# A recurrence with attention and two expert mixtures: expert mixture in the two banks of the values, scores in banks of their own, tanh router, and a new table of places

### Which function is being tuned?

```python
# 1. gated recurrence over T = 256 steps
z = sigmoid(x_t @ W_z + h @ U_z + cond @ C_z + b_z)
r = sigmoid(x_t @ W_r + h @ U_r + cond @ C_r + b_r)
hh = tanh(x_t @ W + (r * h) @ U + cond @ C + b)
h = (1 - z) * h + z * hh
# 2. running mean over t of all h, added to x
x1 = x + mean_{s<=t}(h_s)
# 3. mixture of 8 experts and a shared one, top 2 by sigmoid scores + bias
s = sigmoid([x1, cond] @ router_W); gates = top2(s + bias) -> s / sum
x2 = (silu(x1 @ w1) * (x1 @ w3) @ w2 + sum_e gates_e * (gelu(x1 @ W1e) @ W2e)) / 3
# 4. causal attention, 16 heads of 8, rms norms with EPS = 1.19e-7
h = rms(x2) * n1; q = rms(h @ wq.T) * qn; k = rms(h @ wk.T) * kn; v = h @ wv.T
x3 = x2 + softmax(q @ k.T / sqrt(8), causal) @ v @ wo.T     # first 32 columns unchanged
# 5. mixture of 4 experts of different depths, top 2 of a softmax
out = x1 + x3 + mixture(rms(x3) * n2)                       # first 32 columns get no mixture
```

### Which lines change?

The mixture uses two banks (b3, b4), those of the values; the scores keep b1 and b2 to themselves, and the wait for the previous mixture moves from the first score to the first transpose of the values. The products of e1 go into bb and wait for the gelu of e3; the e3_up products go into ba beside l2, and their two gelus become one of 512 columns. The router is a tanh read straight from the bank instead of a power on GpSimd, an addition and a reciprocal; the conditioning's share is added by a second product in each tile. The epsilons of the rms norms come from a constant extra column. The keys and queries are normalised by one product, and the key cache is written by GpSimd from one copy, instead of by four copies of ScalarE. All places, EXTRA and FILL_AFTER are new.

```diff
-            return (bk_r, bk_z, bk_h) if i == NC - 2 else (b2, b3, b4)
+            return (bk_r, bk_z) if i == NC - 2 else (b3, b4)
@@ TensorE, part1: router
-                mm(b0[:, 0:E1], x1[:, :], part("mix", "rw_x"))
+                mm(b0[:, 0:E1], x1[:, :], part("mix", "rw_x"), stop=False)
+                mm(b0[:, 0:E1], cond_rep[:, :, :], part("mix", "rw_c"), start=False)
@@ TensorE, scores
                         if m == 0 and half == 0:
-                            pe.wait_ge(S["kc_ready"], nth("kc_ready", i))
                             pe.wait_ge(S["qm_ready"], nth("qm_ready", i))
-                            if i == NC - 1:
-                                pe.wait_ge(S["xn_ready"], nth("xn_ready", i - 1))
-                            elif i:
-                                pe.wait_ge(S["moe_ready"], nth("moe_ready", i - 1))
...
+                        if b == 0:
+                            pe.wait_ge(S["kc_ready"], nth("kc_ready", i, g + 1))
@@ TensorE, values
+                        if c == 0 and g == 0:
+                            if i == NC - 1:
+                                pe.wait_ge(S["xn_ready"], nth("xn_ready", i - 1))
+                            elif i:
+                                pe.wait_ge(S["moe_ready"], nth("moe_ready", i - 1))
@@ TensorE, mixture
-                    last = wide(bc, col, name, k)
+                    if col == 0:
+                        pe.wait_ge(S["hid_ready"], nth("hid_ready", i, 1))
+                    last = wide(bb, col, name, k)
...
-                    last = mm(bb[:, k * P:(k + 1) * P], f("e3_up", k), gf[:, 4, :])
+                    last = mm(ba[:, (2 + k) * P:(3 + k) * P], f("e3_up", k), gf[:, 4, :])
@@ ScalarE
+                act.activation(sm[:, 0:8], b0[:, 0:E1], ACT.Tanh, scale=0.5).then_inc(S["gate_th"], 1)
...
-                for g in range(G):
...
-                    act.copy(k_c[rows, g, tile_cols(i)], b1[rows, 0:P]).then_inc(S["kc_ready"], 1)
+                act.copy(k_t[:, :], b1[:, 0:P]).then_inc(S["kt_ready"], 1)
...
-                gelu(2, 5, 7, ba)
-                yield next(at)
-                gelu(3, 7, 9, bb)
-                yield next(at)
-                gelu(4, 9, 11, ba)
+                gelu(2, 5, 9)
+                yield next(at)
+                gelu(3, 9, 11)
@@ VectorE, part1 and qkv
-                rms_step(dve.scalar_tensor_tensor(acc[:, :], x2_i, 1.0, x2_i, ALU.mult, ALU.mult, accum_out=rs[:, 0:1]))
...
-                dve.tensor_scalar(rs[:, 1:2], rs[:, 0:1], 1.0 / D, EPS, ALU.mult, ALU.add).then_inc(S["ms_ready"], 1)
+                dve.scalar_tensor_tensor(acc_sq[:, :], acc[:, :], 1.0, acc[:, :], ALU.mult, ALU.mult,
+                                         accum_out=rs[:, 1:2]).then_inc(S["ms_ready"], 1)
...
-                dve.tensor_tensor(heads(k_n[:, :]), heads(qkv_s[:, 2 * P:3 * P]), bcast(r_h[:, HEADS:], 2, [P, HEADS, HD]),
...
-                dve.tensor_tensor(heads(q_n[:, :]), heads(qkv_s[:, P:2 * P]), bcast(r_h[:, 0:HEADS], 2, [P, HEADS, HD]),
...
+                dve.tensor_tensor(heads(qk_n[:, :]), heads(qkv_s[:, P:3 * P]), bcast(r_h[:, :], 2, [P, 2 * HEADS, HD]),
@@ GpSimd
-                pool.tensor_tensor(sm[:, 8:16], e_const[:, :], sm[:, 0:8], ALU.pow).then_inc(S["sig_e"], 1)
+            def cache_k(i):
+                at = when("pool.cache_k", i)
+                for g in range(G):
+                    yield next(at)
+                    pool.wait_ge(S["kt_ready"], nth("kt_ready", i))
+                    pool.tensor_scalar(k_c[:, g, tile_cols(i)], k_t[:, :], part("cst", "head_p", g, 1), 1.0, ALU.mult,
+                                       ALU.mult).then_inc(S["kc_ready"], 1)
```

More of the change, by code:

```diff
@@ L31 @@
     "act.exps": (
[8 rows of a table removed]
[8 rows of a table added]
     ),
     "act.mixture": (
[L42 to L49, removed]
+        (185.01, 187, 189, 191, 197, 200,),
+        (252, 259, 261, 263, 267, 273,),
@@ L50 @@
+        (332, 334, 339, 340, 343, 346,),
+        (393, 396, 401, 402, 405, 408,),
+        (465, 467, 469, 472, 477, 482,),
+        (529, 530, 531, 533, 534, 535,),
+        (577, 606, 609, 610, 613, 614,),
+        (616, 617, 618, 619, 620, 621,),
     ),
     "act.part1": (
[L52 to L56, removed]
@@ L57 @@
-        (411, 415, 425, 428, 434, 466, 478,),
-        (503, 505, 511, 512, 515, 525, 537,),
-        (549, 550, 553, 563, 564, 577, 598,),
[8 rows of a table added]
     ),
     "act.qkv": (
[8 rows of a table removed]
+        (106, 118, 119, 119.01, 120, 121,),
+        (170, 182, 183, 183.01, 184, 185,),
+        (241, 254, 255, 255.01, 256, 257,),
+        (315, 329, 329.01, 330, 331, 331.01,),
+        (377, 387, 387.01, 388, 389, 389.01,),
+        (441, 451, 451.01, 452, 453, 453.01,),
+        (504, 517, 518, 519, 521, 522,),
+        (556, 571, 572, 573, 574, 575,),
@@ L70 @@
     ),
     "act.spreads": (
[8 rows of a table removed]
[8 rows of a table added]
     ),
     "dve.attention": (
[9 rows of a table removed]
[9 rows of a table added]
     ),
     "dve.gate": (
[8 rows of a table removed]
[8 rows of a table added]
     ),
     "dve.mixture": (
[L103 to L110, removed]
+        (195, 196, 198, 202, 203, 204, 206,),
@@ L111 @@
+        (265, 266, 267, 278, 279, 280, 281,),
+        (341, 342, 343, 350, 351, 352, 354,),
+        (404, 406, 407, 410, 411, 412, 414,),
+        (475, 476, 477, 484, 485, 486, 488,),
+        (548, 550, 552, 563, 565, 568, 570,),
+        (614, 615, 616, 625, 626, 628, 629,),
+        (636, 638, 640, 645, 646, 647, 648,),
     ),
     "dve.part1": (
[8 rows of a table removed]
[8 rows of a table added]
     ),
     "dve.prefix": (
[L123 to L130, removed]
+        (63, 64, 65, 65.01,),
+        (127, 128, 129, 129.01,),
+        (199, 200, 201, 201.01,),
+        (257, 260.01, 267.01, 268,),
+        (320, 321, 322, 322.01,),
+        (385, 386, 386.01, 389,),
+        (447, 449, 450, 450.01,),
+        (512, 513, 515,),
     ),
     "dve.qkv": (
-        (111, 112, 120, 121, 122,),
-        (185, 186, 195.01, 196.01, 198.01,),
@@ L135 @@
[L135 to L140, removed]
+        (107, 108, 115,),
+        (172, 173, 180,),
+        (243, 244, 251,),
+        (318, 319, 326,),
+        (377, 378, 384,),
+        (441, 443, 448,),
+        (506, 508, 514,),
+        (578, 579, 582,),
     ),
     "dve.router": (
[8 rows of a table removed]
[8 rows of a table added]
     ),
     "dve.setup": (
-        (0, 1, 2, 3, 4, 19, 20, 21, 22, 23, 24, 25,),
+        (0, 1, 2, 2.01, 3, 20, 21, 22, 23, 24, 25, 26,),
@@ L154 @@
     ),
     "pe.mixture": (
[12 rows of a table removed]
[13 rows of a table added]
     ),
     "pe.part1": (
[16 rows of a table removed]
[16 rows of a table added]
     ),
     "pe.qkv": (
-        (125,),
-        (218,),
-        (294,),
-        (339,),
-        (417,),
-        (497.01,),
-        (604,),
-        (713,),
+        (118,),
+        (183,),
+        (254,),
+        (329,),
+        (387,),
+        (451,),
+        (520,),
+        (631,),
     ),
     "pe.scores": (
[8 rows of a table removed]
-    ),
-    "pe.setup": (
-        (17,),
[8 rows of a table added]
     ),
     "pe.values": (
[16 rows of a table removed]
[17 rows of a table added]
+    ),
+    "pool.cache_k": (
+        (7, 8, 9, 10,),
+        (18, 19, 20, 21,),
+        (30, 31, 32, 33,),
+        (42, 43, 44, 45,),
+        (53, 54, 55, 56,),
+        (65, 66, 67, 68,),
+        (77, 78, 79, 80,),
+        (89, 90, 91, 92,),
@@ L227 @@
     ),
     "pool.cache_v": (
-        (3, 4, 5, 6,),
-        (10, 11, 12, 13,),
-        (19, 20, 21, 23,),
-        (28, 29, 30, 31,),
-        (37, 38, 39, 41,),
-        (46, 47, 48, 49,),
-        (55, 56, 59, 60,),
-        (64, 65, 66, 68,),
+        (2, 3, 4, 6,),
+        (12, 13, 14, 15,),
+        (24, 25, 26, 27,),
+        (36, 37, 38, 39,),
+        (48, 49, 50, 51,),
+        (60, 61, 62, 63,),
+        (72, 73, 74, 75,),
+        (84, 85, 86, 87,),
     ),
     "pool.mixture": (
-        (14, 17,),
@@ L240 @@
-        (24, 26,),
-        (34, 35,),
-        (43, 44,),
-        (52, 53,),
-        (61, 62,),
+        (17, 22,),
+        (29, 34,),
+        (41, 46,),
+        (57, 58,),
         (69, 70,),
-        (71, 72,),
+        (81, 82,),
+        (93, 94,),
+        (95, 96,),
     ),
     "pool.part1": (
-        (1, 2,),
-        (8, 9,),
-        (16, 18,),
-        (25, 27,),
-        (33, 36,),
-        (42, 45,),
-        (51, 54,),
-        (58, 63,),
+        (1,),
+        (11,),
+        (23,),
@@ L257 @@
+        (35,),
+        (47,),
+        (59,),
+        (71,),
+        (83,),
     ),
     "pool.qkv": (
-        (7,),
-        (15,),
-        (22,),
-        (32,),
+        (5,),
+        (16,),
+        (28,),
         (40,),
-        (50,),
-        (57,),
-        (67,),
-    ),
-}
-FILL_AFTER = (0, 0, 0, 0, 928, 0, 0, 0, 0, 0, 0, 0, 0, 0, 0, 0, 0, 0, 0, 0, 0, 0, 0, 0, 0, 0, 0, 0, 0, 0, 0, 0, 0, 0,
```

(203 more changed lines are left out.)

30 lines of the change are left out of this document (8 added, 22 removed), and 235 rows, old and new, of tables (FILL_AFTER, WHEN).

### Where does the old version spend its time?

One profiled execution on the slowest core, in us unless ns is written; L12 is line 12 of the kernel. 1 busy time (PEld: TensorE's weight loads), 2 busy tenths in 40 slices (PEclk: granted clock), 3 DMA queues, 4 the chain that ended last, 5 costly groups with the idle time before them and its releaser, 6 DMA issues.

```text
span 608.3 us, 13528 instructions
## 1 busy us (share of the span) xinstructions
PE 595.8 (98%) x4972; PEld 525.2 (86%) x4972; DVE 310.2 (51%) x1773; ACT 273.5 (45%) x1189; POOL 93.0 (15%) x81
## 2 busy tenths in 40 slices
PE   9999999999999999999999999999999999999797
PEld 6777888888889989899998989989899888886786
DVE  3443455445546654566455655556645564643424
ACT  1333333334435444344545435544365547354942
POOL 5000100410042004100310000500004015104001
DMA  8000000000000000000000000000000000000000
GB/s 324 2 2 1 2 1 2 1 2 1 2 3 1 6 2 1 1 2 6 1 1 2 1 6 1 2 1 2 6 2 1 2 5 1 2 5 1 1 5 6
DMA packets 2371, 6.31 MB, mean 10 GB/s; under 512 B 384, under 2 KB 1792, under 8 KB 2048
## 3 DMA queue, kind: packets, MB, share of 16 engines
q1 hardware_dynamic: 2304, 5.45, 2.4%
HBM read 4.92 MB, written 0.52 MB: 9 GB/s over the span
## 4 chain that ended last, share of the span: by engine, by line
PE 94%; ACT 3%; DVE 2%; issue 1%; POOL 0%; DVEq 0%
PE b L475 32%; PE bk_r L475 27%; PE bk_h L475 21%; PE bk_z L475 10%; PE b L479 4%; ACT L848 1%; ACT p_e L848 1%; ACT L876 0%; ACT ge L801 0%; ACT p_t L861 0%; DVE ao_m L1148 0%; ACT gf L876 0%; DVE acc L1033 0%; DVE nmax L1128 0%; ACT L881 0%
## 5 line engine op out<-in xcount | busy, mean ns | idle before, releaser
L475 PE MATMUL bk_h<-idle 128*128 128x384 bf16 (+6 forms) x633 | 124.2, 307 | 1.1 <-DVE idle L1246 1.1
L775 ACT ACTIVATE tr<-bk_r 128x4 f32<-128x4 f32 x256 | 44.4, 173 | 152.3 <-PE bk_r L475 152.2
L916 DVE SCALAR_TENSOR_TENSOR g_in<-tr,hist 128x4 f32<-128x4 f32 x256 | 42.4, 165 | 108.7 <-ACT tr L775 107.6
L475 PE MATMUL bk_z<-hist,u_half 128*128 128x4 f32 x512 | 93.3, 253 | 0.0
L780 ACT ACTIVATE th<-bk_h 128x4 f32<-128x4 f32 x256 | 44.5, 174 | 108.3 <-PE bk_h L475 107.8
L475 PE MATMUL bk_r<-kept,u_half 128*128 128x4 f32 x510 | 92.4, 252 | 0.0
L475 PEld LDWEIGHTS bk_h<-g_in,u_half 128*128 128x128 f32 x512 | 77.4, 190 | 16.1 <-DVE g_in L916 0.2
L475 PEld LDWEIGHTS bk_r<-new,u_half 128*128 128x128 f32 x510 | 77.1, 190 | 15.9
L475 PE MATMUL bk_r<-idle 128*128 128x384 bf16 (+6 forms) x453 | 88.2, 295 | 0.0
L923 DVE SCALAR_TENSOR_TENSOR new<-tz,th 128x4 f32<-128x4 f32 x256 | 41.7, 163 | 91.0 <-ACT th L780 89.3
L475 PE MATMUL bk_r<-new,u_half 128*128 128x4 f32 x510 | 82.2, 232 | 0.0
(11 more groups left out here) (210 smaller groups left out, 883.1 us busy)
## 6 DMA issues: line engine op xcount, KB each, us to landing
ffn_sb<-ffn SPq DMA_DIRECT2D x1, 1986.0 KB, 11.6
mix_sb<-mix SPq DMA_DIRECT2D x1, 1416.0 KB, 7.3
rec_sb<-rec SPq DMA_DIRECT2D x1, 576.0 KB, 3.4
out<-fin SPq DMA_DIRECT2D x8, 64.0 KB, 1.5
x_sb<-xT SPq DMA_DIRECT2D x1, 448.0 KB, 4.4
...
```

The source lines that it names most:

```text
L475: return pe.matmul(o, w, r, start=start, stop=stop, skip_group_check=True)
L775: act.activation(tr[:, t % 2, :], at(bk_r, t), ACT.Tanh, scale=0.5).then_inc(R["r_act"], 1)
L916: dve.scalar_tensor_tensor(g_in[:, t % 2, :], tr[:, t % 2, :], 1.0, h_of(t - 1), ALU.add, ALU.mult).then_inc(R["g_ready"], 1)
```

### How fast was the old version?

| what | us |
| --- | --- |
| time, median of 3 runs | 610.33 (610.23 to 610.55) |
| time of the profiled execution | 610.09 |
| its span | 608.3 |
| TensorE busy | 595.8 (98%) |
| TensorE weight loads busy | 525.2 (86%) |
| VectorE busy | 310.2 (51%) |
| ScalarE busy | 273.5 (45%) |
| GpSimd busy | 93.0 (15%) |
| chain of waits: share of TensorE | 94% |

### What did the forecast say?

The prediction took TensorE to bound the kernel everywhere, through the recurrence and then the tail. Its sum was 610.3 - 22 (moved work) - 14.6 (filler) + 5 (fuller recurrence) + 3 (waits) = about 581.5 us, range 573 to 593.

### Did it help?

The kernel now needs 5.8% less time.

The changed kernel takes 575.3 us (median; 574.66 to 575.5) against 610.28 us: a ratio of 0.9424, with a 95% interval of 0.9408 to 0.9441. The profiled execution took 574.66 us, with a span of 572.7 us. Two single executions ran at a lower mean granted clock, 608.99 us at 0.952 with the new places and the old arithmetic, and 646.39 us at 0.936 for the kernel before; the ratios leave them out, the medians do not.

A forecast was written before the change was run, and what follows sets the result against it.

The forecast's parts named there:

- filler term: In the tail: the filler table falls from 40,672 to 12,928 columns, taken as 14.6 us less.
- new waits: Waits that filler used to cover may show again, for 3 us more.
- Work moved out of the tail: After the recurrence: seventy-four fewer places of TensorE work, at 0.297 us each, take off about 22 us.
- A fuller recurrence: In the recurrence: moved work mostly replaces filler, but fuller places overflow somewhat, adding 5 us.
- The small instructions: Tanh router, constant columns, single q/k product and merged gelu take small instructions out of chains; given nothing of their own.
- The way to a slower end: GpSimd copies behind the power and two-bank mixture products stall TensorE, 5 us per tile, 620 us; slower given 0.04.

### Why was the prediction right, and where a step of it failed?

The forecast was 581.5 us, 573 to 593, and the kernel takes 575.3 us: the side was right and the time lies in the range, 6.2 us below the likeliest value. (Its terms add up to 581.7 us.) It came that near partly by luck: its filler term had no mechanism behind it, and 11.6 us of filler and new waits stood where 17.2 us of waiting went.

**The main cause.** The time fell because less work of TensorE is left once the recurrence has ended, 69.9 us where there were 91.7 us, and less waiting beside it, 15.4 us where there were 32.6 us: the tail takes 85.3 us instead of 124.3 us. With only the new banks and places, and the old arithmetic, the kernel took 583.75 us and the tail lost 35.4 us of the 39.1 us that it loses in the full change. With only the new arithmetic at the old places it took 616.7 us, slower than before.

**Work moved out of the tail: forecast 22 us, measured 21.8 us.** The forecast took off 74 places at their mean of 0.297 us of work, and that was the right measure. That this needs the new banks was read from the code and not run: in the new order tile 5's scores stand at places 457 to 512, partly ahead of tile 4's mixture (465 to 488); with the old wait in front of the scores TensorE, in order, would stand before a mixture that is behind them.

**Filler: forecast 14.6 us less as a saving of its own. This step failed.** The filler did shrink, by 13.5 us, but it is hardly a cost. With all 21.4 us of it left out, the kernel before took 612.9 us, 2.6 us more, its tail was 5.3 us longer, with a start 2.0 us shorter, TensorE idled 25.9 us of the tail, and the granted clock there fell to 0.93 on average; where the clock stood at 1.00, only 1.1 us were gained. With the 7.9 us of the changed kernel left out it took 578.4 us, 3.1 us more; 47.8 us into the tail, with the clock at 1.00 so far and 7.3 us of the filler gone, it was 0.06 us ahead. Filler stands almost wholly in time that is waited anyway. What fell was the waiting: filler and idle time together went from 32.6 to 15.4 us, 17.2 us less. The forecast had 14.6 - 3 = 11.6 us for the two.

**Where the waiting went.** A part of it was table loads of ScalarE, which the forecast didn't have at all: ten in the tail before, three after, at 1.28 us each. In the kernel before, exps of tile 7 alternated with gelus of tile 6. Grouping its gelus on ScalarE alone (four loads fewer) took 2.8 us off the tail; putting two gelus of the changed kernel between exps (four loads more) added 7.1 us. So four loads are worth 2.8 us in the one schedule, and 7.1 us in the other, some 2 us of that by the low clock behind them. How the rest of the 17.2 us divides between the other three loads, the shorter chains and fewer hand-overs between mixtures and scores was not isolated.

The Trainium skill, ScalarE: Activation LUTs, section What ACT_TABLE_LOAD costs, gives a load of about 1283 ns plus a drain of about 1380 ns, some 2.66 us a switch. The traces agree on the 1283 ns to the digit, but show no drain of that length: in the changed kernel with four more loads the exp begins 0.01 us after its load ends and the load 0.02 us after the piece before it on the chain. The 1.28 us is what was used here.

**A fuller recurrence: forecast 5 us, measured 6.1 us.** Filler fell by 23.6 us, but packed stretches now make 24 to 25 steps in 48 us. The conditioning's product in each tile is a part of it that wasn't counted: 14 records of 8 columns take 2.6 us there, against 0.4 us for the two of the kernel before. The moved work is not all of the rest: the new arithmetic at the old places made the recurrence 5.6 us longer with nothing moved, and the old arithmetic at the new places 9.0 us. The two do not add up, and the 6.1 us were not divided further.

**The small instructions: forecast nothing. Too low.** Under the new places the tanh router, the constant columns, the single q/k product and the key cache on GpSimd are worth 2.8 us in the recurrence and 3.7 us in the tail, by the kernel with the new places and the old arithmetic, whose router stands three places later as well. Under the old places they are worth nothing (tail 2.5 us longer, recurrence 5.6 us longer). The forecast treated them as separate from the places, and they are not.

**The start: forecast nothing, measured 2.7 us.** It isn't of the change: the kernel before reached its first tanh of r at 10.9 us, and the same kernel with only its tail altered at 8.9 us. In the slower start the same products took up to twice as long (4.34 against 3.81 us for the first 13, then 1.94 against 0.99 us for six). Of the 35.6 us by which the two profiled spans differ, 32.9 us are the change.

**The way to a slower end** (copies behind the GpSimd power of 5.4 us, products in two banks waiting for the gelu, 5 us a tile, 620 us in all) did not come about in the changed kernel: TensorE is busy 479.03 of 479.2 us in the recurrence. The 620 us are also not what the condition gives: they are the forecast's 581.5 us and about 40 us, with the whole gain of the tail in them, where the tail was to be shortened little. The power itself did come onto the chain that ended last, once, in tile 7, where the kernel before has no such piece:

```profile
520.29 5.46 POOL r_h L1274
```

TensorE worked on tile 6's values in that time, streamed five idle products (1.2 us) and stood 0.2 us. A milder form of the stalls showed when the arithmetic stood at the old places, as 2.1 us of waits for the merged gelu.
